# An attention and feed-forward kernel on one core: its opening rebuilt, with stacks copied on chip and batch 1 projected early

### What does this kernel compute?

```python
def attn(h):                       # h = layernorm(x)
    q, k, v = h @ Wq.T, h @ Wk.T, h @ Wv.T
    q = q * cos + rotate_half(q) * sin;  k = k * cos + rotate_half(k) * sin
    q, k, v = split_heads(...)
    k_feat, q_feat = elu(k) + 1, elu(q) + 1
    mem_out = (q_feat @ (k_feat.T @ v)) / (q_feat @ k_feat.sum(tokens))
    attn = softmax(q @ k.T / 4) @ v
    return (g * mem_out + (1 - g) * attn) @ Wo.T          # g = sigmoid(gate)
x = x + attn(layernorm(x))
h2 = layernorm(x)
x = x + fwht(silu(h2 @ W1.T) * (h2 @ W3.T)) @ W2.T
```

### What does the change do?

Partition order: the columns of Wq and Wk are permuted on the host (`by_dim`), so that partition = 8 * dimension + head within the half; the rotation table and the mask follow. A 16-row part of a stack now has its rows eight apart, beginning at row 0, 4 or 5 (`ROW_AT`), with the maximum rows at 2 and 3. `parts` and `write_parts` are gone: each stack part is one DMA from `part_hi` or `part_lo` in SBUF. `k_stack` is filled with ones in one memset (the rows of `q_stack` against them are zero). ACT issues the three k parts of batch 0, c = 0, itself.

Order: W2 is loaded into `prob`, which is free until the first exponential, right behind W3; the x of batches 2 and 3 and Wo come after the stacks of batch 0. POOL zeroes `wo` first, holds the `k_stack` memset until `ln_normalise(0)` is done, and holds the `w13_lo` subtractions until the lo parts of batch 0 are done, in eight pieces of 128x512. Batch 1 is normalised and projected before round 0 (into the exp banks, its transposes into `pv_bank`). `features(0)`, its transposes and `memory(0)` move into round 0, as do all four `hadamard`s (behind the scores of heads 12 to 15, in `down_bank` and `pv_bank`), whose results go to `w2_half`. Butterflies 1 and 2 have four instructions of 128x512 each and stand later on DVE; `w2_lo` moves into POOL's round 1.

```diff
-MAXROW = 64
+ROW_STEP = 8
+ROW_AT = (0, 4, 5)
+MAXROW = 2
+        had_bank = down_bank, pv_bank
+        w2_half = (wide_raw[:, 0, 0, :].rearrange(...), prod[:, 2:4, :, :].rearrange(...))
+        w2_in_raw = prob[:, 0:4, :, :].rearrange("p a t n -> p (a t) n")
+        def hT_bank(b):
+            return pv_bank if b == 1 else misc_bank[0]
+        def head_bank(b, c):
+            return exp_bank[c] if b == 1 else qk_bank[c]
+        def stack_count(b):
+            return 16 * (6 + 7 * b)
...
         # sync
-            sp.wait_ge(wqkv_hi_s, 3)
-            sp.wait_ge(wqkv_lo_s, 3)
-            sp.dma_start(w2_raw, w2T.rearrange("(c p) n -> p c n", p=P)).then_inc(w2_in, 16)
...
+            sp.dma_start(w2_in_raw, w2T.rearrange("(c p) n -> p c n", p=P)).then_inc(w2_in, 16)
+            def late_loads():
+                for b in range(2, NB):
+                    sp.dma_start(xs[:, b], xv(x, b)).then_inc(x_in[b], 16)
...
             def load_stacks(b, c):
-                sp.wait_ge(parts_out[c], 32 * (b + 1))
...
                     sp.wait_ge(exp_ps, NH * (b - 1) + HH * (c + 1))
                     sp.dma_start(q_stack[MAXROW:MAXROW + 2, HH * c:HH * c + HH, :].bitcast(F32),
+                                 zeros[:].unsqueeze(1).broadcast_to([2, HH, S])).then_inc(stack_in[c], 16)
+                for src, ready, slots in ((part_hi, part_hi_s, ((0, 0), (0, 2), (1, 0), (1, 1))),
+                                          (part_lo, part_lo_s, ((0, 1), (1, 2)))):
+                    sp.wait_ge(ready, DC * b + c + 1)
+                    for m, s in slots:
+                        if b == 0 and c == 0 and m == 1:
+                            continue
+                        sp.dma_start((q_stack, k_stack)[m][ROW_AT[s]:P:ROW_STEP, HH * c:HH * c + HH, :].bitcast(F32),
+                                     src[:, c, m, :].bitcast(F32)).then_inc(stack_in[c], 16)
...
         # scalar
             def exp_head(b, h):
+                if NH * b + h == 0:
+                    act.wait_ge(had_ps, 4)
...
             def evac_hadamard(u):
+                if u == 0:
+                    act.wait_ge(w1_lo_s, 4)
+                if u == 2:
+                    act.wait_ge(rope_sum, 2 * DC)
...
+            evac_hT(1)
+            split_parts(0, 0)
+            load_first_k()
+            evac_v(0)
+            split_parts(0, 1)
+            evac_v(1)
+            exp_elu(0)
+            evac_kfT(0)
...
         # gpsimd
+            pool.memset(wo[:], 0.0).then_inc(wo_zero, 1)
             pool.memset(q_stack[:].bitcast(F32), 0.0).then_inc(stack_zero, 1)
...
             ln_power(0)
-            pool.memset(k_stack[:].bitcast(F32), 0.0).then_inc(k_zero, 1)
-            pool.wait_ge(k_zero, 1)
-            pool.memset(k_stack[MAXROW:MAXROW + 2].bitcast(F32), 1.0).then_inc(stack_zero, 1)
+            pool.wait_ge(ln_xn, TT)
+            pool.memset(k_stack[:].bitcast(F32), 1.0).then_inc(stack_zero, 1)
+            pool.memset(zeros[:], 0.0).then_inc(zeros_set, 1)
             ln_power(1)
-            pool.memset(wo[:], 0.0).then_inc(wo_zero, 1)
+            pool.wait_ge(part_lo_s, DC)
...
         # vector, before round 0
             ln_statistics(1)
+            ln_normalise(1)
+            gate_weights()
             rope_product(0, 0)
             rope_product(0, 1)
             first_rope_sum(0)
             rope_product(0, 2)
             first_low_part(0)
+            low_hT(1)
             rope_product(0, 3)
...
         # tensor, before round 0
+            transpose_rows(1)
             for tt in range(TT):
                 project_v(0, tt)
-            transpose_rows(1)
-            hadamard(0)
-            transpose_features(0)
-            hadamard(1)
+            for part in range(4):
+                project_qk(1, part)
             scores(0, (0, 1))
-            memory(0)
+            for tt in range(TT):
+                project_v(1, tt)
...
-                    if h in (6, 7) and r == 0:
-                        hadamard(h - 4)
+                    if h >= 12 and r == 0:
+                        hadamard(h - 12)
+                    if h == 6 and r == 0:
+                        transpose_features(0)
+                    if h == 8 and r == 0:
+                        memory(0)
```

More of the change, by code:

```diff
@@ L287, in _ @@
             for r in ROUNDS:
-                if has(r + 1):
-                    for c in range(DC):
-                        write_parts(r + 1, c)
                 if has(r):
@@ L318, in evac_hT @@
                     act.wait_ge(v_ps, b)
-                act.activation(hT_hi[:], misc_bank[0][:], ACT.Copy).then_inc(hT_hi_s, 1)
+                act.activation(hT_hi[:], hT_bank(b)[:], ACT.Copy).then_inc(hT_hi_s, 1)
             def split_parts(b, c):
@@ L438, in _ @@
                     split_parts(r + 1, 1)
+                if r == 0:
+                    for u in range(4):
+                        evac_hadamard(u)
                 if has(r - 2):
@@ L773, in _ @@
             first_low_part(1)
-            ln_normalise(1)
             first_negative_part()
-            features(0)
-            low_hT(1)
-            gate_weights()
             row_maxima(0, (0, 1))
-            memory_strips(0)
             for r in range(0, NB + 1):
@@ L786, in _ @@
                         combine(r - 1, 2)
+                    if h == 2 and r == 0:
+                        features(0)
+                    if h == 9 and r == 0:
+                        memory_strips(0)
                     if 3 <= h < 7 and has(r + 1):
@@ L818, in _ @@
                     features(r + 1)
+                if r == 0:
+                    butterfly(dve, 1)
                 ffn_gate(chunk(r - 1, 5))
@@ L821, in _ @@
                     low_hT(r + 2)
+                if r == 0:
+                    butterfly(dve, 2)
                 ffn_gate(chunk(r - 1, 6))
@@ L857, in transpose_rows @@
                 pe.wait_ge(ln_xn, TT * (n + 1))
-                bank = claim(misc_bank[0] if which == 1 else pv_bank)
+                bank = claim(hT_bank(b) if which == 1 else pv_bank)
                 for c in range(DC):
@@ L872, in project_qk @@
                 c, m = divmod(part, 2)
-                bank = claim(qk_bank[c]) if m == 0 else qk_bank[c]
+                bank = claim(head_bank(b, c)) if m == 0 else head_bank(b, c)
                 cols = slice(c * P, c * P + P)
@@ L1043, in hadamard @@
                     pe.wait_ge(w2_in, 16)
-                bank = claim(exp_bank[u % 2])
+                bank = claim(had_bank[u % 2])
                 for k in range(2):
-                    mm = pe.matmul(bank[:, k, :], had, w2_raw[:, 2 * u + k, :], start=True, stop=True)
+                    mm = pe.matmul(bank[:, k, :], had, w2_in_raw[:, 2 * u + k, :], start=True, stop=True)
                 mm.then_inc(had_ps, 1)
@@ L1079, in _ @@
                         project_out(r - 1, h - 1)
-                    if h in (9, 10) and has(r + 1):
+                    if h in (9, 10) and r >= 1 and has(r + 1):
                         project_v(r + 1, h - 9)
```

127 lines of the change are left out of this document (57 added, 70 removed).

### What does the profiler show before the change?

The page is one execution under the profiler, slowest core; times in us unless marked ns, Lnnn a source line. Parts: engine busy times, 40 slices in busy tenths (PEclk is TensorE's granted clock), DMA queues, the critical chain, the costliest instruction groups (busy, mean ns, idle before and its releaser), DMA issues.

```text
span 252.6 us, 4048 instructions
## 1 busy us (share of the span) xinstructions
PE 200.2 (79%) x1444; PEld 169.1 (67%) x1444; DVE 174.9 (69%) x341; ACT 97.8 (39%) x196; POOL 95.7 (38%) x73
## 2 busy tenths in 40 slices
PE   0064066886897949999999699999879999959894
PEld 0064055873544939997788599877769986748893
DVE  6966862498898597838879967448998562962442
ACT  2261131042884012368810325686021577312231
POOL 7919500069450738323610492152021215111332
PEclk9999655799997997999999899999999999997999
DMA  6919299313087103002790130066800100000101
GB/s 217 384 29 260 86 176 120 38 43 130 0 122 114 22 31 111 31 2 51 79 128 1 43 114 20 4 91 99 109 0 0 49 0 3 1 1 0 44 0 42
DMA packets 16940, 17.67 MB, mean 70 GB/s; under 512 B 1676, under 2 KB 16268, under 8 KB 16908
## 3 DMA queue, kind: packets, MB, share of 16 engines
q1 hardware_dynamic: 16168, 16.68, 31.9%
q10 hardware_dynamic: 752, 0.73, 0.9%
HBM read 11.93 MB, written 5.24 MB: 68 GB/s over the span
## 4 chain that ended last, share of the span: by engine, by line
PE 43%; issue 22%; DVE 17%; POOL 8%; DMA 6%; SPq 2%; ACT 2%; POOLq 0%; DVEq 0%; ACTq 0%
DVE rowmax_pad L628 5%; DMA k_stack<-parts 5%; PE score_bank L901 5%; PE score_bank L1010 4%; PE exp_bank L919 4%; DVE xn L611 4%; PE down_bank L1032 4%; POOL hid_lo L525 4%; PE exp_bank L1010 3%; PE misc_bank L848 2%; DVE prod L639 2%; PE pv_bank L936 2%; PE misc_bank L849 2%; PE misc_bank L850 2%; PE misc_bank L969 2%
## 5 line engine op out<-in xcount | busy, mean ns | idle before, releaser
L628 DVE TENSOR_REDUCE rowmax_pad<-score_bank 128x2 f32<-128x512 f32 x64 | 42.8, 685 | 17.8 <-PE score_bank L901 17.8
L525 POOL TENSOR_TENSOR hid_lo<-wide_raw,hid_hi 128x256 fp32r<-128x256 f32 x32 | 25.0, 782 | 70.6 <-ACT hid_hi L400 67.1
L367 ACT ACTIVATE prob<-exp_bank 128x512 f32<-128x512 f32 x64 | 37.8, 601 | 15.4 <-PE exp_bank L919 15.1
L901 PE MATMUL score_bank<-k_stack,q_stack 128*128 128x256 f32 x128 | 31.1, 337 | 14.7 <-DVE rowmax_pad L628 10.5
L901 PEld LDWEIGHTS score_bank<-k_stack,q_stack 128*128 128x128 f32 x128 | 21.8, 205 | 20.0 <-DVE rowmax_pad L628 10.8
L919 PE MATMUL exp_bank<-q_stack,k_stack 128*128 128x256 f32 x128 | 28.5, 306 | 2.5 <-DMA q_stack<-nmT_lo 1.4
L919 PEld LDWEIGHTS exp_bank<-q_stack,k_stack 128*128 128x128 f32 x128 | 19.2, 189 | 14.0 <-issue 8.2
L506 POOL TENSOR_TENSOR roped<-prod 128x512 f32<-128x512 f32 x6 | 7.6, 1271 | 44.0 <-DVE prod L639 44.0
L738 DVE SCALAR_TENSOR_TENSOR wide_raw<-wide_raw,score_bank 128x256 f32<-128x256 f32 x16 | 6.7, 418 | 23.3 <-ACT wide_raw L394 23.3
L861 PE MATMUL misc_bank<-cst,xn 128*128 128x128 f32 x16 | 3.4, 351 | 23.9 <-DVE xn L611 23.9
L1032 PE MATMUL down_bank<-w_hi,hid_hi 128*128 128x256 f32 x64 | 17.5, 296 | 1.4 <-ACT hid_hi L400 1.4
(11 more groups left out here) (117 smaller groups left out, 547.4 us busy)
## 6 DMA issues: line engine op xcount, KB each, us to landing
q_stack<-parts SPq DMA_DIRECT2D x24, 128.0 KB
k_stack<-parts SPq DMA_DIRECT2D x24, 128.0 KB
parts<-part_hi SPq DMA_DIRECT2D x8, 256.0 KB, 2.2
parts<-part_lo SPq DMA_DIRECT2D x8, 256.0 KB, 2.4
xs<-in_x SPq DMA_DIRECT2D x4, 256.0 KB, 6.6
wide_raw<-in_w1T SPq DMA_DIRECT2D x1, 1024.0 KB, 8.2
wide_raw<-in_w3T SPq DMA_DIRECT2D x1, 1024.0 KB, 10.0
narrow_raw<-in_w2T SPq DMA_DIRECT2D x1, 1024.0 KB, 6.0
```

The source lines that it names most:

```text
L367: act.activation(prob[:, h % 8], exp_bank[h % 2][:], ACT.Exp, scale=SCALE).then_inc(prob_s, 1)
L525: pool.tensor_tensor(hid_lo[:, n % 3, :], ffn_work[n % 3], hid_hi[:, n % 3, :].bitcast(F32), ALU.subtract).then_inc(hid_lo_s, 1)
L628: dve.tensor_reduce(rowmax[:, h, :], score_bank[h % 2][:], AX.X, ALU.max).then_inc(rowmax_s, 1)
L901: mm = pe.matmul(bank[:, tt, :], q_stack[:, h, tt * P:tt * P + P], k_stack[:, h, :], start=True, stop=True)
```

### How long did it take before?

| | us |
|---|---|
| median of 3 runs | 251.76 (251.26 to 253.08) |
| time of the profiled execution | 254.45 |
| its span | 252.6 |
| PE busy in the span | 200.2 (79%) |
| DVE busy | 174.9 (69%) |
| ACT busy | 97.8 (39%) |
| POOL busy | 95.7 (38%) |
| start of the first scores | 41.60 |
| transpose of the row maxima of batch 0 | 60.09 |

### What was predicted before the run?

PE (79% busy) and DVE (69%) fill the middle; waits before 41.60 us, and a little at 77.73, can give. Opening 15.3, less 0.9 scores pass and 0.9 boundary, is 13.5: 251.76 to 238.3 us, range 234 to 244.

### Faster or slower?

New time over old: 0.934, so faster.

The median is 235.62 us (234.95 to 239.81, 4 runs) against 252.42 (251.26 to 254.45, 4 runs) in the same comparison: ratio 0.934, 95% interval 0.929 to 0.939, 16.8 us less. The profiled execution took 235.63 with a span of 233.8, against 254.45 with 252.6. Some executions of a kernel run 1.5% or more above its others at a lower granted clock; the ratios leave them out (here the one of 239.81), and the profiled execution of the first experiment is one of them.

The account below looks back on a forecast made before the run.

Parts of the forecast that it names:

- rival 1: Opening: memset does not block (1.6 us less), copies hide behind the projection (up to 1.5 less); 235.2 to 236.7; chance 0.27.
- Normalising: Opening: with POOL idle, the two normalising instructions take about 0.7 instead of 7.17 us, ending at 6.8; gain 6.1.
- The memset and `wqkv_lo`: Opening: POOL's `k_stack` memset blocks `wqkv_lo[0]`, so the first projection starts at 11.7; unblocked 10.1, before 15.63.
- Sum and `part_lo` unblocked: Opening, batch 0 projected at 16.8: products and sum unblocked at 0.69 us each, done 18.9; `part_lo` done 21.3.
- Copies: Opening: stack copies issued from 20.6, 0.47 us each; 4.15 us transfer plus 1.5 there and back, landing 26.3 (24.0 to 28.5).
- Second projection in cover: Opening: `project_qk(1)` from 22.0 to 24.8, covered by the copies; at 1.2 GHz to 27.1, 0.8 past them.
- Scores pass of round 0: First scores to transpose of the maxima: sum 20.6 less 1.2, so 19.4 against 18.49 us; 0.9 lost.
- the 1.2 for a backlog of PE: Scores pass of round 0: 1.2 us taken off because PE's backlog lets DVE run on.
- Boundary: Round 0 to 1: `combine(0, 0)` 14 to 15 us after the first exponential, mostly covered by PE's backlog; 0.9 lost.
- Later rounds: Rounds 1 to 4: same instructions and PE-bound boundaries, nothing gained or lost.
- my own signs of being wrong: Scores starting after 30, scores pass over 23 us, or later rounds changing length by more than 1 us.
- Rival 3: Stack copies slower than DRAM reads: break-even at T = 12.4 us per set, 265 at 16 us; chance 0.04.

Follow-up runs that it names:

- the first experiment: Changed kernel with the 16 rows of each stack part as neighbours instead of eight apart: median 246.07 us, ratio 0.972 to the kernel before.
- the last experiment: Changed kernel with Hadamard products earlier, plus butterflies, POOL's reciprocal root of batch 2 and `norm_linear` reordered: 231.76 us, ratio 0.918 to the kernel before.

### Why was the prediction right, step by step?

The forecast was 238.3, the median 235.62, inside 234 to 244. Of the cases it is the one I had put second (rival 1): the memset does not block and the copies hide behind the projection, 235.2 to 236.7.

- *Normalising*: 0.7 predicted, 0.74 measured, end at 6.8 both. Right.
- *The memset and `wqkv_lo`*: the failed step. I took blocked, first matmul at 11.7; it was 10.30, and the run with the memset already going shows that it is not blocked. The nearest row, L611, was near by its neighbour on POOL and not by its own form. Size of the error: 1.4 us at the matmul.
- *Sum and `part_lo` unblocked*: right. Batch 0 was projected at 15.3 (16.8 less the 1.4); `part_lo` ended at 18.9 where I had 21.3: another 1.0 came from PE being at 2.4 GHz (granted clock 1.00 from 14.3 to 21.0) for V and the transposes, which put `hT_hi` at 17.08 to 17.68 instead of 19.9.
- *Copies*: rate right, 204 to 212 GB/s where the middle of my bounds was about 185. From first issue to arrival some 5.9, against 5.7 taken. An issue took about 0.6 us instead of 0.47, so the last one started 1.6 us after the first, not 0.9.
- *Second projection in cover*: right, and it fell to 1.2 GHz half way (0.11 then 0.21 us each), ending at 23.9 against the copies' 24.2. First scores 24.23 against 26.3: 2.1 us early, all of it from the memset and from PE's clock.
- *Scores pass of round 0*: 20.35 measured, 19.4 predicted, 18.49 before. The terms I listed add up to 19.6, not to the 20.6 of my sum, so less the 1.2 the step gave 18.4 and was 2.0 short. The hadamards are not where it is: I had 2.9 for them, and the trace has 2.1 (0.41, 0.40 and 0.41 idle, 0.91 before the transpose). Two other terms failed. The 1.40 us of DVE behind `memory(0)`, at a granted clock of 0.50, were not in the sum. And the 1.2 for a backlog of PE that lets DVE run on did not come. 19.6 - 0.8 + 1.4 makes 20.2.
- *Boundary*: I lost 0.9; measured from transpose to third maximum 24.83 against 25.48 before, 0.65 gained. `combine(0, 0)` came 14.3 after the first exponential product (predicted 14 to 15) and was covered by PE's backlog, as said; besides, PE's granted clock was 1.00 from the transpose to that maximum, against 0.93 before.
- *Later rounds*: "nothing gained or lost" failed by 2.45 us, by the clock in two stages, not by work. A change of more than 1 us there was one of my own signs of being wrong.
- *Rival 3*: its 265 at T = 16 should read 262.4 by its own rule (238.3 + 10.3 + 13.8).

By the profiled executions: 17.37 - 1.86 + 0.04 + 0.80 + 2.45 and the rounding of the rest make 18.8. By steps the prediction had 13.5: 2.1 too little in the opening, 1.0 too much in the scores pass, 1.7 too little at the boundary and 2.5 in the clock. Between the medians it is 16.8, since the profiled execution before was 2.0 us above its median; which part of the 18.8 falls out by that is not known.

So the opening was right in its mechanisms but for one. That the median lies in the interval of rival 1 is in part luck: rival 1 knew nothing of the 2.45 us of clock nor of the boundary's gain, and these stand against a scores pass that was 2.0 us worse than its terms.

The parts undone one by one cost 9.7 (row spread), 8.8 (DRAM and the order of SP's list), 6.9 (projection) and 2.2 to 2.5 (each hold on POOL, one from a single execution and one not clear of noise), more together than the whole change. In the first three PE also had a lower granted clock in the scores pass of round 0 (0.75, 0.66 and 0.73 against 0.82), so these costs are not sums of the parts' own work. No two parts were undone together.

### What carries over to other kernels?

When a profile shows a long instruction beside short ones of the same shape, find out whether it is blocked, and by what form; then check who is next on that engine before holding the blocker back, because the stall moves to the next instruction of a form that can be blocked. For a copy that rearranges partitions, try rows that lie apart as its target: here they doubled the rate. Work put at the very end of a pass, behind the last head, was paid for here; put it where its engine waits. And when a stage comes out longer than its terms, read the idle times of its busiest engine one by one before naming a cause: here three different waits made up what looked like one.

### What did the hardware show that was not expected?

- A POOL memset does not hold up a DVE `tensor_tensor` with both inputs in SBUF (0.63 us beside it) and holds up the `tensor_scalar` of the normalising for its whole length (3.96 us for two that take 0.74); a POOL subtraction holds up both (4.21, 4.91 and 4.99 us).
- Copies from SBUF to SBUF into 16 neighbouring rows run at 99 to 110 GB/s, into 16 rows eight apart at 204 to 212, with the DMA engines full in both; from DRAM into rows eight apart at 217 to 234, the engines not full (share 0.71 and 0.82).
- A 16 KB instruction fetch took one DMA engine for 0.93 us, and the sixteenth of a copy that was left on one engine ended 1.4 and 2.0 us after the other fifteen (changed kernel, and the last experiment).
- Issuing such a copy takes 0.6 us of the queue, against 0.47 for the reads from DRAM into neighbouring rows before. Reads from DRAM into rows eight apart also take 0.6, and so do copies from SBUF into neighbouring rows.
- The same instructions in the scores pass of round 2 took 26.10 us at a granted clock of 1.00, 26.96 to 27.24 at 0.94, and 26.10 at 0.93 where the low stretch fell on DVE's busy time; changes in the opening altered it.
